# Maxima of the first attention by groups of four PSUM banks: tiles of the mask, strips of the heads, two banks a reduction

## The edit

The 12 ring blocks of a batch's maxima become three groups, `aq0` to `aq2`. A group takes all four ring banks at once, one bank for each set of four heads that share a strip of 32 rows. Its mask is written by 16 products of 32x32 tiles; its heads by products of 24 rows, one on each of the four row strips, so keys are no longer laid out block-diagonally. VectorE reduces two banks with one instruction and frees two banks at a time, first those that the next single block needs. The mask table gets a copy by strips, ScalarE copies the turned keys with one instruction in place of four, GpSimd no longer zeroes the key buffers, and the order of the ring blocks in a step is rewritten. The diff, cut:

```diff
+QUADS = ["aq0", "aq1", "aq2"]
...
     def add(self, step, name):
-        self.at[step, name] = len(self.at)
+        key = step, name
+        self.at[key] = len(self.at)
+        if name in QUADS:
+            self.first[key] = self.singles % self.banks // 2
+            self.needs[key] = sorted(x for x in set(self.last) if x)
+            for b in range(self.banks):
+                self.last[b] = (self.banks, self.halves + 1 + (b // 2 != self.first[key]))
+            self.halves += 2
+            self.frees[key] = (self.banks, self.halves)
+        else:
+            b = self.singles % self.banks
+            self.banked[key] = b
+            self.needs[key] = [x for x in [self.last[b]] if x]
+            self.count[b] += 1
+            self.last[b] = self.frees[key] = (b, self.count[b])
+            self.singles += 1
...
-        kq_a = sb("kq_a", [P, E * HID], F32R)
+        kq_a = sb("kq_a", [P, 5 * T], F32R)
...
-            nc.gpsimd.memset(kta[:, :, :].bitcast(F32), 0.0)
-            nc.gpsimd.memset(kta_1[:, :, :].bitcast(F32), 0.0).then_inc(blocks_zero, 1)
...
-                for i in range(lo, hi):
-                    o = mask_rows(s, f"am{i}", i)
-                    q, k = (qs[:, i, 0:P], ks[:, :, 0:P]) if i < 4 else \
-                        (qs[:, (i - 4) // 2, P:], ks[:, 2 * (i % 2):2 * (i % 2) + 2, :])
-                    nc.tensor.matmul(o, q, k, start=False, stop=True, skip_group_check=True).then_inc(full, 1)
+                heads, keys, q0 = (4, P, 0) if i == 0 else (2, T, P)
+                o = fill(s, f"aq{i}")[:, :, :].rearrange("p a (h k) -> p a h k", h=heads)
+                for j in range(4):
+                    for a in range(4):
+                        strip = slice(RG * a, RG * (a + 1))
+                        nc.tensor.matmul(o[RG * j:RG * (j + 1), a, :, keys - P:], ident_b[strip, strip],
+                                         qmask_strips[strip, j, :].unsqueeze(1).broadcast_to([RG, heads, P]),
+                                         start=True, stop=False, tile_position=(RG * a, RG * j),
+                                         skip_group_check=True)
+                for h in range(heads):
+                    b = h if i == 0 else 2 * (i - 1) + h
+                    for a in range(4):
+                        rows = slice(RG * a, RG * a + NROW)
+                        mm = nc.tensor.matmul(o[:, a, h, :], qs[rows, b, q0:q0 + P], ks[rows, 0:keys],
+                                              start=False, stop=h == heads - 1, tile_position=(RG * a, 0),
+                                              skip_group_check=True)
+                mm.then_inc(full, 1)
...
-                maxima_a(s, 0, 1)
+                maxima_a(s, 0)
                 if "TA" in on:
                     turn_out(s)
                 if "SB" in on:
                     pe.wait_ge(v_in, s + 1)
                     values(s, 0)
-                maxima_a(s, 1, 3)
                 maxima(s, 1, 2)
-                maxima_a(s, 3, 4)
                 values(s, 1)
                 weights(s, 0)
+                scores(s, 1)
                 if "TA" in on:
                     project_out_a(s)
-                maxima(s, 2, 4)
-                scores(s, 1)
-                maxima(s, 4, 6)
-                maxima_a(s, 4, 6)
+                max_rows_a(s, 0)
+                maxima(s, 2, 6)
+                maxima_a(s, 1)
                 scores(s, 2)
-                max_rows_a(s, 0)
                 if "TB" in on:
-                    project_out(s, 0, 1)
-                maxima_a(s, 6, 7)
-                if "TB" in on:
-                    project_out(s, 1, 2)
+                    project_out(s, 0, 2)
                 if "PB" in on:
                     pe.wait_ge(xn_in, s + AHEAD["PB"] + 1)
                     turn_x(s, "bx", xn)
-                maxima_a(s, 7, 8)
                 values(s, 2)
-                maxima_a(s, 8, 9)
-                maxima(s, 6, 8)
+                maxima_a(s, 2)
+                if "SA" in on:
+                    scores_a(s, 0)
                 if "PB" in on:
                     project(s, 0, 0, 1)
...
+                for half in (RING.first[s, f"aq{i}"], 1 - RING.first[s, f"aq{i}"]):
+                    two = slice(2 * half, 2 * half + 2)
+                    to = r[:, 0, two, :] if i == 0 else r[:, 1, two, 2 * (i - 1):2 * i]
+                    nc.vector.tensor_reduce(to, ps_r[:, two, :].rearrange("p a (h k) -> p a h k", h=4 if i == 0 else 2),
+                                            AX.X, ALU.max).then_inc(freed[RING.banks], 1)
...
-                for a in range(4):
-                    strip = slice(RG * a, RG * (a + 1))
-                    ins = nc.scalar.activation(keys_a(s + AHEAD["PA"])[strip, a, :], ps_r[strip, b, 0:T], ACT.Copy)
-                ins.then_inc(free[b], 1)
+                nc.scalar.activation(keys_a(s + AHEAD["PA"]), ps_r[:, b, 0:T], ACT.Copy).then_inc(free[b], 1)
```

More of the change, by code:

```diff
@@ L68 @@
 NCH = len(CHUNKS)
-ORDER = [("TA", "tv0"), ("TA", "tv1"), ("MB", "bm0"), ("MA", "am0"), ("TA", "ot0"), ("TA", "ot1"), ("SB", "bv0"),
[5 rows of a table removed]
+ORDER = [("TA", "tv0"), ("TA", "tv1"), ("MB", "bm0"), ("MA", "aq0"), ("TA", "ot0"), ("TA", "ot1"),
[5 rows of a table added]
          ("PA", "ax"), ("MB", "bm10"), ("MB", "bm11"), ("PB", "p10"), ("PB", "p11"), ("MB", "nmT"), ("SA", "av0"),
@@ L82 @@
 ROUTED = [NB - 2, NB]
-AM = [f"am{i}" for i in range(12)]
+QUADS = ["aq0", "aq1", "aq2"]
 PROJECTED = [f"p{t}{i}" for t in range(NT) for i in range(3)]
 TURNED_A = ["qT0", "qT1", "kT"]
-OPENING = {FIRST + 1: [(FIRST + 1, x) for x in AM[:8] + ["nm0", "ax"] + AM[8:] + ["qkv", "nm1", "av0"] + TURNED_A]
-           + [(FIRST + 2, x) for x in AM[:8] + ["nm0"]] + [(FIRST + 1, "av1")]
-           + [(FIRST + 2, x) for x in ["ax", "qkv"] + AM[8:] + ["nm1"]],
+OPENING = {FIRST + 1: [(FIRST + 1, x) for x in ["aq0", "aq1", "nm0", "ax", "aq2", "qkv", "nm1", "av0"] + TURNED_A]
+           + [(FIRST + 2, x) for x in ["aq0", "aq1", "nm0"]] + [(FIRST + 1, "av1")]
+           + [(FIRST + 2, x) for x in ["ax", "qkv", "aq2", "nm1"]],
            NB - 2: [(NB - 2, x) for x in ["bm0", "bm1", "bv0", "bm2", "bm3", "bv1", "sm0", "cnt0", "bm4", "bm5", "bv2"]
@@ L94 @@
            FIRST + 2: [(FIRST + 2, x) for x in ["tv0", "tv1", "ot0", "ot1", "ao0", "ao1"] + TURNED_A + ["av0", "bx"]]
-           + [(FIRST + 3, x) for x in AM[:4]] + [(FIRST + 2, x) for x in PROJECTED[:3]]
-           + [(FIRST + 3, x) for x in AM[4:8] + ["nm0"]] + [(FIRST + 2, x) for x in PROJECTED[3:] + ["av1"]]
-           + [(FIRST + 3, x) for x in AM[8:] + ["nm1"]]
+           + [(FIRST + 3, "aq0")] + [(FIRST + 2, x) for x in PROJECTED[:3]]
+           + [(FIRST + 3, x) for x in ["aq1", "nm0"]] + [(FIRST + 2, x) for x in PROJECTED[3:] + ["av1"]]
+           + [(FIRST + 3, x) for x in ["aq2", "nm1"]]
            + [(FIRST + 2, x) for x in ["r00", "r01", "r02", "r10", "r11", "r12"]]}
@@ L112, in __init__ @@
     def __init__(self, banks):
-        self.banks, self.at = banks, {}
+        self.banks, self.at, self.banked, self.needs, self.frees, self.first = banks, {}, {}, {}, {}, {}
+        self.singles, self.halves = 0, 0
+        self.count, self.last = [0] * banks, [None] * banks
         for step in range(FIRST, NB):
@@ L126, in add @@
     def add(self, step, name):
-        self.at[step, name] = len(self.at)
+        key = step, name
[14 more added lines that the diff above has]
+            self.singles += 1
     def bank(self, step, name):
-        return self.at[step, name] % self.banks
+        return self.banked[step, name]
     def full(self, step, name):
         return self.at[step, name] + 1
-    def freed(self, step, name):
-        return self.at[step, name] // self.banks
 RING = Ring(4)
@@ L176, in consts @@
     by_strip = np.tile(by_key.reshape(4, RG, P).transpose(1, 0, 2).reshape(RG, 4 * P), (4, 1))
-    b = np.concatenate([np.eye(P), add_row, by_query, by_key, np.ones((P, P)), tri, top_row, by_strip], 1)
+    by_strip_q = np.tile(by_query.reshape(4, RG, P).transpose(1, 0, 2).reshape(RG, 4 * P), (4, 1))
+    b = np.concatenate([np.eye(P), add_row, by_query, by_key, np.ones((P, P)), tri, top_row, by_strip, by_strip_q], 1)
     return f, b.astype(np.float32).astype(np.dtype("bfloat16"))
@@ L188 @@
 CB_STRIPS = 7 * P
-CB = CB_STRIPS + 4 * P
+CB_QSTRIPS = CB_STRIPS + 4 * P
+CB = CB_QSTRIPS + 4 * P
 WB_IN = 16 * 7
@@ L248, in build @@
         kmask_strips = cbt[:, CB_STRIPS:CB_STRIPS + 4 * P].rearrange("p (j t) -> p j t", j=4)
+        qmask_strips = cbt[:, CB_QSTRIPS:CB_QSTRIPS + 4 * P].rearrange("p (j t) -> p j t", j=4)
         wa = sb("wa", [P, QA + DA])
@@ L264, in build @@
         xf_all = x_all
-        kq_a = sb("kq_a", [P, E * HID], F32R)
+        kq_a = sb("kq_a", [P, 5 * T], F32R)
         qta = kq_a[:, 0:4 * T].rearrange("p (b t) -> p b t", b=4)
-        kta = kq_a[:, 4 * T:].rearrange("p (a t) -> p a t", a=4)
+        kta = kq_a[:, 4 * T:]
         lg_all = sb("lg_all", [P, NTILES, E])
```

(90 more changed lines are left out.)

## The program it belongs to

```python
q = (x @ Wq + bq).reshape(Bx, Tx, HEADS, HD)        # 16 heads of 8
k = (x @ Wk + bk)[:, :, None, :]                    # one head, shared
v = (x @ Wv + bv)[:, :, None, :]
q = _apply_rope(q, sin, cos, HD)
k = _apply_rope(k, sin, cos, HD)
att = jnp.einsum('bthd,bThd->bhtT', q, k) / math.sqrt(HD)
att = jnp.where(causal, -jnp.inf, att)
att = jax.nn.softmax(att, axis=-1)                  # needs the maximum of each row
out = jnp.einsum('bhtT,bThd->bthd', att, v).reshape(Bx, Tx, Cx)
...
x = _layernorm(x + _L0_attn_ref(x, ...), axis=-1)
x = _layernorm(x + _L0_ffn_ref(x, ...), axis=-1)
```

## Where the time went without the edit

| | before |
|---|---|
| median of three runs | 530.83 us |
| the profiled execution, its span | 531.8 us |
| TensorE products busy | 464.8 us, 87% |
| TensorE weight loads busy | 255.6 us, 48% |
| VectorE busy | 371.2 us, 70% |
| ScalarE busy | 229.3 us, 43% |
| GpSimd busy | 163.0 us, 31% |
| chain that ended last | TensorE 67%, VectorE 19%, ScalarE 7% |

### Profiler output for the unedited kernel

How to read it: one execution, slowest core, us unless ns; L and a number is a source line. 1 busy time by engine, 2 the same in 40 slices (tenths; PEclk the granted TensorE clock), 3 DMA queues, 4 the chain that set the end, 5 groups by cost and what they waited for, 6 DMA issues and landing times.

```text
span 531.8 us, 8294 instructions
## 1 busy us (share of the span) xinstructions
PE 464.8 (87%) x2932; PEld 255.6 (48%) x2932; DVE 371.2 (70%) x1022; ACT 229.3 (43%) x432; POOL 163.0 (31%) x202
## 2 busy tenths in 40 slices
PE   3777886999999999999999999989978989889930
PEld 2433434455455645554563556346344536566630
DVE  3525588868786786878688867856894645765785
ACT  1252523484384358417633843464244142444532
POOL 5311050420243042314222430413233556043451
PEclk9958799899999999999999999999999899899985
DMA  7500000000003002000300030020052163013123
GB/s 209 199 2 1 2 1 1 3 1 2 1 4 81 1 4 62 21 2 2 81 2 1 4 80 1 4 68 15 1 171 70 32 157 108 2 59 113 55 79 99
DMA packets 19094, 23.93 MB, mean 45 GB/s; under 512 B 2630, under 2 KB 15374, under 8 KB 18158
## 3 DMA queue, kind: packets, MB, share of 16 engines
q1 hardware_dynamic: 15308, 18.29, 12.7%
q0 software_dynamic: 1648, 4.07, 2.7%
q10 hardware_dynamic: 2098, 1.05, 0.7%
HBM read 16.81 MB, written 6.28 MB: 43 GB/s over the span
## 4 chain that ended last, share of the span: by engine, by line
PE 67%; DVE 19%; ACT 7%; issue 3%; POOL 2%; DMA 1%; ACTq 1%; POOLq 0%; DVEq 0%
PE ps_r L1004 8%; PE ps_r L1028 7%; PE ps_st L969 5%; PE ps_r L874 5%; PE ps_r L717 5%; PE ps_st L1274 5%; PE ps_r L775 4%; PE ps_r L1017 3%; PE ps_st L958 3%; PE ps_r L851 3%; ACT pt L1959 3%; DVE rmax_a L1372 2%; DVE rmax L1372 2%; PE ps_r L1294 2%; PE ps_r L825 2%
## 5 line engine op out<-in xcount | busy, mean ns | idle before, releaser
L608 POOL TENSOR_TENSOR qkr<-qkr,prod 128x512 f32<-128x512 f32 (+1 forms) x48 | 52.3, 1094 | 181.7 <-DVE prod L1498 181.6
L1372 DVE TENSOR_REDUCE rmax_a<-ps_r 128x2 f32<-128x512 f32 (+1 forms) x96 | 62.7, 685 | 48.9 <-PE ps_r L851 48.8
L1372 DVE TENSOR_REDUCE rmax<-ps_r 128x2 f32<-128x512 f32 (+1 forms) x96 | 62.4, 683 | 16.8 <-PE ps_r L983 12.4
L717 PE MATMUL ps_r<-cbt 128*128 128x256 bf16 (+1 forms) x192 | 63.2, 329 | 5.3 <-ACT qbuf L1997 1.9
L1959 ACT ACTIVATE pt<-ps_st 128x1024 f32<-128x1024 f32 x48 | 46.9, 1018 | 29.7 <-PE ps_st L969 29.7
L645 POOL TENSOR_TENSOR oT<-pvb,oT 128x1024 f32<-128x1024 f32 x14 | 32.9, 2372 | 68.4 <-DMA oT<-inv_dram 68.4
L1950 ACT ACTIVATE pt<-ps_st 128x1024 f32<-128x1024 f32 x48 | 46.5, 1023 | 16.8 <-PE ps_st L759 16.7
L2030 ACT ACTIVATE pvb<-ps_r 128x512 f32<-128x512 f32 x32 | 19.0, 597 | 74.4 <-PE ps_r L1004 74.2
L1028 PE MATMUL ps_r<-wqkv,xT_b 128*128 128x512 f32 x96 | 49.7, 623 | 0.8 <-DVE prod L1498 0.3
L1004 PE MATMUL ps_r<-pt,vb 128*64 128x512 f32 x192 | 48.2, 608 | 2.2 <-ACT pt L1959 2.0
L717 PEld LDWEIGHTS ps_r<-cbt 128*128 128x128 bf16 x192 | 18.9, 99 | 53.3 <-issue 37.3
(11 more groups left out here) (243 smaller groups left out, 866.5 us busy)
## 6 DMA issues: line engine op xcount, KB each, us to landing
oT<-inv_dram SPq DMA_DIRECT2D x14, 512.0 KB, 5.8
xs_dram<-pvb SPq DMA_DIRECT2D x1, 2048.0 KB
pt<-in_L_ffn_w SPq DMA_DIRECT2D x2, 1024.0 KB, 7.8
ys_dram<-qkr SPq DMA_DIRECT2D x14, 128.0 KB, 1.9
qkr<-xs_dram POOLq DMA_DIRECT2D x4, 256.0 KB, 3.8
x_all<-in_L_attn_x ACTq DMA_DIRECT2D x1, 896.0 KB, 7.2
pvb<-xs_dram POOLq DMA_DIRECT2D x3, 256.0 KB, 4.9
out<-x_all SPq DMA_DIRECT2D x1, 640.0 KB, 3.9
```

The lines of the kernel that those rows point to most:

```text
L608: nc.gpsimd.tensor_tensor(part, part, prod[:, (3 * t + i) % 2, 0:w], ALU.add).then_inc(add_in, 1)
L717: nc.tensor.matmul(o[:, :, P * (i >= 4):], ident_b, qmask.unsqueeze(1).broadcast_to([P, heads, P]), start=True, stop=False, skip_group_che ...
L1372: nc.vector.tensor_reduce(heads_of(i), ps_r[:, b, :].rearrange("p (h k) -> p h k", h=4 if i < 4 else 2), AX.X, ALU.max).then_inc(free[b], 1)
```

## Forecast, written ahead of the run

TensorE was taken as the bound mid-kernel: about 6.7 us saved less 3.6 us of stops leaves 3 us a batch, 15 us over five batches, less 1 us in the opening, giving 517 us, from 504 to 530.

## On the chip

Change in run time: +14.2%.

The kernel became slower: 605.56 us (median of four runs, 605.1 to 607.07) against 530.3 us on the same chip, a ratio of 1.142 (95% interval 1.138 to 1.146).

A forecast was written before the change was run, and what follows sets the result against it.

The forecast's parts named there:

- The saving: TensorE's work on a batch's first-attention maxima mid-kernel: 9.8 us removed, 1.3 and about 1.8 us added, about 6.7 us saved.
- the stops: TensorE's wait at each four-bank group mid-kernel: 1.2 us a group, 3.6 us a batch.
- the clock: TensorE's granted clock in the steady steps: the prediction gave no term for any fall.
- a gain of 3 us a batch: Steady steps mid-kernel: about 6.7 us saved less 3.6 us of stops leaves 3 us; 15 us over five batches.
- TensorE sets the time in the middle of the kernel: Mid-kernel, TensorE busy 19.83 and 20.00 of 20 us; work leaving it shortens a 50 us batch unless a new wait appears.
- the price of the old blocks: Removed per batch: 12 head products at 0.50 us, 8 narrow masks at 0.28, 4 wide at 0.39; together 9.8 us.
- The price of the new work: Added per batch in the three groups: 1.3 us for three sets of masks, about 1.8 us for the products.
- The first half of the ring: After a group, nothing else may use the ring until VectorE returns half of it, about 1.2 us later.
- the likeliest case: Whole kernel: 517 us; faster by over 0.5% given chance 0.8.
- the way to slower: TensorE drains, waits 3 us at each group: 9 us against 6.7 saved; about 544 us. Chance of slower 0.12.
- The opening: Steps forming the other three batches' maxima, VectorE and TensorE taking turns over four banks: 1 us lost in all.
- the steps behind: Steps after the last first-attention maxima: the prediction had no term for them.

## Afterwards

### Why the prediction was wrong

517 us was predicted, from 504 to 530; 605.56 us was measured. The main cause: TensorE, which had set the time alone, now stands still for VectorE around the groups of four banks, 41.2 us in the five steady steps (those that form one batch's first-attention maxima among all other stages) where it had been 3.2 us, and after many of these stops it runs at 1.2 GHz in place of 2.4 (granted clock 0.50), another 26 us or so; the cheaper products saved about 10 us. That is +54 us in that stage, of +73 in the profiles.

The steps of the prediction that failed are thus three terms of its sum for one batch. The saving, put at 6.7 us, was 2.0 to 2.3 us; the stops, put at 3.6 us, were 7.6 us; and the clock, which had no term at all, took about 5.3 us. So a gain of 3 us a batch became a loss of 11.

*TensorE sets the time in the middle of the kernel, so what leaves it shortens the kernel unless a new wait takes its place.* Right for the kernel before: TensorE was busy for 236.0 of 239.2 us. It held only as long as the ring kept VectorE's lag away from TensorE.

*TensorE saves about 6.7 us a batch.* Wrong in size; about 2 us came. What failed here is the price of the old blocks: the busy times of mask and product were added, 0.39 + 0.50 us for a wide block. But the product begins while the mask still counts as busy, as the timeline of the kernel before shows:

```profile
212.24 0.39 PE L717 MATMUL ps_r<-cbt 128*128 128x512 bf16 x1
212.28 0.58 PE L851 MATMUL ps_r<-kq_a 128*128 128x512 f32 x1
212.70 0.39 PE L717 MATMUL ps_r<-cbt 128*128 128x512 bf16 x1
212.74 0.58 PE L851 MATMUL ps_r<-kq_a 128*128 128x512 f32 x1
```

From start to start a wide block is 0.46 us and a narrow one about 0.36, so twelve (four wide, eight narrow) were 4.7 us and not 9.8. The price of the new work was near: 3.1 us were predicted, and the groups take 1.04, 0.71 and 0.70 us at full clock, 2.45 us together. By these distances 2.3 us a batch were saved; the remainder of the sum over the five steps gives 2.0.

*A stop of 1.2 us for each group, 3.6 us a batch.* Wrong in size; the new idle time is 38 us in five steps, 7.6 us each. The first half of the ring came back about as forecast, with a stop of 1.33 us behind the first group. But a second stop of 0.74 or 0.80 us stood behind that, the third group had one of 0.70 to 0.90 us ahead of it and one of 0.62 us behind, and the largest part lies ahead of the second group, about 3.6 us a step. TensorE had run out of blocks there, since the order moves the second pair of scores, 2.6 us of work that needs no ring bank, ahead of the output projection on which VectorE's residual, layer norm and four reductions hang, and the group may not begin before the last of these has emptied its bank. VectorE works with hardly a pause from 257 us to the end of that stop (263.2 us); these are its residual, two of the reductions and the last two:

```profile
256.99 0.63 DVE L1461 TENSOR_TENSOR y_a<-ps_r,x_all 128x128 f32<-128x128 f32 x2 [4.78 <-PE ps_r L749]
...
258.48 1.28 DVE L1387 TENSOR_REDUCE rmax<-ps_r 128x4 f32<-128x512 f32 x2
...
261.89 1.28 DVE L1387 TENSOR_REDUCE rmax<-ps_r 128x2 f32<-128x512 f32 x2
```

Putting back those scores alone took the changed kernel from 605.6 to 584.5 us. Asking of the old single blocks, in the new order, that all four banks be empty took 561.1 to 586.8 us. Each is a large part, and neither is all: the same move of the scores in the kernel before cost 7.5 us.

*The clock was not in the sum*, neither in the likeliest case nor in the way to slower. That way (TensorE drains and waits, 3 us at each group, 544 us) named the right mechanism and stopped at the length of the wait. What followed came on top, about 26 us against 38 us of new idle time: the twelve score products of 1.66 us took up to 2.93 us behind the longest stop. With useless products put into that stop the granted clock stayed at 1.00 behind the second group in all five steps, and the kernel took 587.6 in place of 605.6 us. The Trainium skill, in "TensorE: Matmul & The Clock Gate", section "A second HAM failure mode: psum-queue depth-cycling", describes a kernel that cycles through PSUM banks, whose short pauses of TensorE make the clock swing between its two levels; this trace agrees, with 1.00 and 0.50 in turn in every step.

*The opening (the steps that form the three first batches' maxima) loses 1 us.* It lost 12.8 us, with the order of its blocks unchanged: products and reductions take turns over the full ring. From 13 us to the end of the opening TensorE's waits for the reductions of these maxima go from 5.5 to 17.5 us, and the granted clock goes from 0.87 to 0.82. Old single blocks without the wait for four empty banks had an opening of 100.1 us and with it one of 108.7 us, at mean clocks of 0.97 and 0.89 (the kernel before 102.7 us at 0.88); the share of the wait and that of the clock were not separated.

*Nothing was expected of the steps behind.* The one that follows the last maxima forms none, and still takes 46.8 in place of 42.8 us, by the moved scores: with them put back it takes 43.0 us, and in the kernel before with that move alone 46.4 us.

### What to carry to other kernels

Price a pair of products that overlap by the distance from one start to the next, not by adding busy times. A block that needs a whole ring empty turns a ring into a single buffer: TensorE's lead over the engines that empty it goes to zero at each such block, so work that needs no bank has to stand ahead of it (while they catch up) as well as behind it. And where TensorE is the bound, a stop can cost twice, once for its length and once for a slow stretch behind it (38 and about 26 us in the five steady steps here); useless products in the stop are a cheap test of the second part.

### What the runs showed of the hardware that was not expected

The clock fell not only after one long pause. Behind the first group two stops of 1.33 and 0.74 us, with one pair of transposes between them, were followed by about 3.3 us at 0.50: the window from 246 to 253 us of the changed kernel has TensorE busy for 4.93 of 7.00 us at a mean clock of 0.76.

```profile
246.00:253.00 7.00, 4.93 (x25) 1.57 (x25) 3.05 (x3) 1.58 (x5) 3.02 (x2) 0.76 0.37 78
```

Nor did the length of the stops alone decide. Around the third group of that step stops of 0.70 and 0.62 us, with the group's products and the first attention's scores between them, left the clock at 1.00. One step earlier stops of 0.74 and 0.62 us, with the same work between them, were followed by about 3.3 us at 0.50. The windows, the earlier step first:

```profile
215.00:222.00 7.00, 5.83 (x53) 2.61 (x53) 4.57 (x7) 2.82 (x6) 1.18 (x1) 0.76 0.02 4
275.00:282.00 7.00, 5.59 (x59) 2.22 (x59) 5.23 (x9) 3.10 (x6) 1.28 (x1) 1.00 0.00 0
```

Of the five steady steps the clock fell behind the first and the second group in all five, and behind the third in two. What made the difference there, no run here shows.
